# Layer norms on ScalarE, gamma and beta on GpSimd, one normalisation of O per row block, and four split-probability buffers

## What was changed

Both norms become one ScalarE activation per 128 tokens, x times rs plus sh, where GpSimd computes sh = -mean x rs after the power. Gamma and beta of the second norm are then applied by two GpSimd passes over both token blocks at once. O is divided by the sums once for all eight heads of 128 tokens, and TensorE waits for it once in eight units. The split probabilities get a fourth buffer, and the later steps of the second norm each move by one.

```diff
 POW_2_AT = 28
-H_AT = 29
-H_HI_AT = 30
-H_LO_AT = 31
-TURN_H_AT = 32
+CENTRE_AT = 29
+AFFINE_AT = 30
+H_HI_AT = 31
+H_LO_AT = 32
+TURN_H_AT = 33
 ROUTE_AT = 36
...
         probs = [sb(f"probs{i}", [P, KEYS], F32) for i in range(3)]
-        p_hl = [sb(f"p_hl{i}", [P, 2, KEYS], F16) for i in range(3)]
+        p_hl = [sb(f"p_hl{i}", [P, 2, KEYS], F16) for i in range(4)]
         pt = sb("pt", [P, 4, 2 * KB, P], F16)
         sums = sb("sums", [P, 2 * UNITS], F32)
-        inv_sum = sb("inv_sum", [P, 2, 4], F32)
+        inv_sum = sb("inv_sum", [P, 2, HEADS], F32)
         o_sb = sb("o_sb", [P, INNER], F32)
...
             return (E, n == 1) if n < 2 else ((n - 2) // 2, n % 2 == 1)
+
+        def spread(ap, shape, axis):
+            return ap.unsqueeze(axis).broadcast_to(shape)
...
                 at_least(sp, pv_done, g - 3)
-                sp.dma_start_transpose(pt[:, g % 4, :, :], flat(p_hl[g % 3][:, :, :], "p a k -> p (a k)"))\
+                sp.dma_start_transpose(pt[:, g % 4, :, :], flat(p_hl[g % 4][:, :, :], "p a k -> p (a k)"))\
                     .then_inc(p_turned[g % 4], 16)
...
                 g.tensor_tensor(rs1[:, :], ve1[:, :], minus_half[:, :], ALU.pow).then_inc(rs1_ready, 1)
+                pool.wait_ge(rs1_ready, b + 1)
+                for i in range(TB):
+                    g.tensor_scalar(sh1[:, i:i + 1], mv1[:, i, 0:1], -1.0, rs1[:, i:i + 1], ALU.mult, ALU.mult).then_inc(sh1_ready, 1)
 
             def pow_2(b):
                 pool.wait_ge(ve2_ready, b + 1)
                 g.tensor_tensor(rs2[:, :], ve2[:, :], minus_half[:, :], ALU.pow).then_inc(rs2_ready, 1)
+                pool.wait_ge(rs2_ready, b + 1)
+                for i in range(TB):
+                    g.tensor_scalar(sh2[:, i:i + 1], mv2[:, i, 0:1], -1.0, rs2[:, i:i + 1], ALU.mult, ALU.mult).then_inc(sh2_ready, 1)
+
+            def affine(b):
+                if b == 0:
+                    pool.wait_ge(gamma_ready, 1)
+                    pool.wait_ge(beta_ready, 1)
+                pool.wait_ge(hc_ready, b * 2 + 2)
+                at_least(pool, h_lo_ready, b)
+                g.tensor_tensor(h[:, :, :], hc[:, :, :], spread(gamma_row[:, :], [P, TB, D], 1), ALU.mult).then_inc(h_scaled, 1)
+                pool.wait_ge(h_scaled, b + 1)
+                g.tensor_tensor(h[:, :, :], h[:, :, :], spread(beta_row[:, :], [P, TB, D], 1), ALU.add).then_inc(h_ready, 1)
 
             def probs_lo(u):
                 pool.wait_ge(p_hi_ready, u + 1)
-                g.tensor_tensor(p_hl[u % 3][:, 1, :], probs[u % 3][:, :], p_hl[u % 3][:, 0, :], ALU.subtract)\
+                g.tensor_tensor(p_hl[u % 4][:, 1, :], probs[u % 3][:, :], p_hl[u % 4][:, 0, :], ALU.subtract)\
                     .then_inc(p_lo_ready, 1)
...
                     pow_2(b)
+                if (b := due(s, AFFINE_AT)) is not None:
+                    affine(b)
                 for i in range(TB):
...
                 a_(row_scales[:, matrix(n)[0], :], TBK[:, 0:D], ACT.Copy).then_inc(rowscale_ready, 1)
+
+            def norm_x(b):
+                act.wait_ge(sh1_ready, b * 2 + 2)
+                at_least(act, f_full, front_done(b - 1, XT))
+                for i in range(TB):
+                    a_(x1[:, i, :], x_in[b % XRING][:, i, :], ACT.Identity, bias=sh1[:, i:i + 1], scale=rs1[:, i:i + 1])\
+                        .then_inc(x1_ready, 1)
+
+            def centre(b):
+                act.wait_ge(sh2_ready, b * 2 + 2)
+                at_least(act, h_scaled, b)
+                at_least(act, gate_ready, b * 2 - 2)
+                for i in range(TB):
+                    a_(hc[:, i, :], x2[b % 2][:, i, :], ACT.Identity, bias=sh2[:, i:i + 1], scale=rs2[:, i:i + 1])\
+                        .then_inc(hc_ready, 1)
...
                 act.wait_ge(probs_ready, u + 1)
-                if u >= 3:
-                    act.wait_ge(p_turned[(u - 3) % 4], 16 * ((u - 3) // 4 + 1))
-                a_(p_hl[u % 3][:, 0, :], probs[u % 3][:, :], ACT.Copy).then_inc(p_hi_ready, 1)
+                if u >= 4:
+                    act.wait_ge(p_turned[u % 4], 16 * (u // 4))
+                a_(p_hl[u % 4][:, 0, :], probs[u % 3][:, :], ACT.Copy).then_inc(p_hi_ready, 1)
 
             def o_hi(b, i):
-                act.wait_ge(normed, b * 4 + 2 * i + 2)
+                act.wait_ge(normed, b * 2 + i + 1)
                 at_least(act, o_turned, 16 * (b * 2 + i))
...
                 act.wait_ge(us_ready, b * 2 + j + 1)
+                at_least(act, h_scaled, b + 1)
                 a_(th[:, :, :], us[:, :, :], ACT.Tanh, scale=1.0 / HSCALE).then_inc(th_ready, 1)
...
                         o_hi(b, i)
+                if (b := due(s, NORM_X_AT)) is not None:
+                    norm_x(b)
+                if (b := due(s, CENTRE_AT)) is not None:
+                    centre(b)
                 if (b := due(s, H_HI_AT)) is not None:
...
                 dve.wait_ge(dve_step, step[0])
-
-            def spread(ap, shape, axis):
-                return ap.unsqueeze(axis).broadcast_to(shape)
...
                     v.bn_stats(st1[:, i, :], x_in[b % XRING][:, i, :]).then_inc(stats1, 1)
+                at_least(dve, sh1_ready, b * 2)
                 settle(stats1, b * 2 + 2)
                 for i in range(TB):
                     v.bn_aggr(mv1[:, i, :], st1[:, i, :]).then_inc(var1, 1)
                 dve.wait_ge(var1, b * 2 + 2)
                 v.scalar_tensor_tensor(ve1[:, :], mv1[:, :, 1], EPS, mv1[:, :, 1], ALU.add, ALU.max).then_inc(ve1_ready, 1)
-
-            def norm_x(b):
-                dve.wait_ge(rs1_ready, b + 1)
-                at_least(dve, f_full, front_done(b - 1, XT))
-                for i in range(TB):
-                    last = v.scalar_tensor_tensor(x1[:, i, :], x_in[b % XRING][:, i, :], mv1[:, i, 0:1],
-                                                  rs1[:, i:i + 1].broadcast_to([P, D]), ALU.subtract, ALU.mult)
-                last.then_inc(x1_ready, 1)
...
 
-                half, r = n % 2, n % 2
-                dve.wait_ge(pv_done, (n + 1) * 4)
-                v.reciprocal(inv_sum[:, r, :], sums[:, n * 4 % 32:n * 4 % 32 + 4]).then_inc(inv_ready, 1)
-                at_least(dve, o_lo_ready, n // 2)
+                dve.wait_ge(pv_done, (n + 1) * HEADS)
+                v.reciprocal(inv_sum[:, n % 2, :], sums[:, n * HEADS % 32:n * HEADS % 32 + HEADS]).then_inc(inv_ready, 1)
+                at_least(dve, o_lo_ready, n)
                 dve.wait_ge(inv_ready, n + 1)
-                cols = slice(half * 4 * DH, (half + 1) * 4 * DH)
-                v.tensor_tensor(o_sb[:, cols].rearrange("p (h d) -> p h d", h=4), O[:, cols].rearrange("p (h d) -> p h d", h=4),
-                                spread(inv_sum[:, r, :], [P, 4, DH], 2), ALU.mult).then_inc(normed, 1)
+                v.tensor_tensor(o_sb[:, :].rearrange("p (h d) -> p h d", h=HEADS), O[:, :].rearrange("p (h d) -> p h d", h=HEADS),
+                                spread(inv_sum[:, n % 2, :], [P, HEADS, DH], 2), ALU.mult).then_inc(normed, 1)
...
                 if i == 1:
+                    at_least(dve, sh2_ready, b * 2)
                     settle(stats2, b * 2 + 2)
                     for k in range(TB):
                         v.bn_aggr(mv2[:, k, :], st2[:, k, :]).then_inc(var2, 1)
                     dve.wait_ge(var2, b * 2 + 2)
                     v.scalar_tensor_tensor(ve2[:, :], mv2[:, :, 1], EPS * EPS / (1.0 + EPS), mv2[:, :, 1], ALU.add, ALU.max).then_inc(ve2_ready, 1)
-
-            def second_norm(b):
-                if b == 0:
-                    dve.wait_ge(gamma_ready, 1)
-                    dve.wait_ge(beta_ready, 1)
-                for i in range(TB):
-                    v.scalar_tensor_tensor(hc[:, i, :], x2[b % 2][:, i, :], mv2[:, i, 0:1], gamma_row[:, :],
-                                           ALU.subtract, ALU.mult).then_inc(hc_ready, 1)
-                dve.wait_ge(rs2_ready, b + 1)
-                at_least(dve, h_lo_ready, b)
-                dve.wait_ge(hc_ready, b * 2 + 2)
-                for i in range(TB):
-                    last = v.scalar_tensor_tensor(h[:, i, :], hc[:, i, :], rs2[:, i:i + 1], beta_row[:, :], ALU.mult, ALU.add)
-                last.then_inc(h_ready, 1)
...
                     maximum((s + 1) // 2)
-                if s % 4 == 0 and 0 <= (s - 8) // 4 < ALL_UNITS // 4:
-                    normalise((s - 8) // 4)
                 if (bj := front_due(s, FRONT_LO)) is not None:
...
                     shared_out(b)
+                if s % 8 == 4 and 0 <= (s - 12) // 8 < B * TB:
+                    normalise((s - 12) // 8)
                 if s in WEIGHT_AT:
...
                     stats_x(b)
-                if (b := due(s, NORM_X_AT)) is not None:
-                    norm_x(b)
                 for i in range(TB):
                     if (b := due(s, STATS_2_AT[i])) is not None:
                         stats_2(b, i)
-                if (b := due(s, H_AT)) is not None:
-                    second_norm(b)
```

(9 more changed lines are left out.)

## The computation

```python
def _layernorm(x, axis=-1, eps=1e-05):
    m = jnp.mean(x, axis=axis, keepdims=True)
    v = jnp.var(x, axis=axis, keepdims=True)
    return (x - m) / jnp.sqrt(v + eps)

# attention, x1 = _layernorm(x), x2 = ctx_1024
q1, k1, v1, k2, v2 = x1 @ Wq1, x1 @ Wk1, x1 @ Wv1, x2 @ Wk2, x2 @ Wv2   # split in 8 heads
k, v = jnp.concatenate([k1, k2], axis=1), jnp.concatenate([v1, v2], axis=1)
attn = jax.nn.softmax(jnp.einsum('bihd,bjhd->bhij', q1, k) * scale, axis=-1)
x = x + jnp.einsum('bhij,bjhd->bihd', attn, v).reshape(B, N1, h * d) @ Wo + bo
# feed forward, on _layernorm(x)
mu = jnp.mean(x, axis=-1, keepdims=True)
var = jnp.mean(jnp.square(x - mu), axis=-1, keepdims=True)
h = (x - mu) / jnp.sqrt(var + LN_EPS) * ln_gamma + ln_beta
shared_out = jax.nn.silu(jnp.einsum('btd,fd->btf', h, sw1)) @ sw2.T
probs = jax.nn.softmax(h @ router_w.T, axis=-1)
# each token's best expert, scaled by its probability, is added to shared_out and to x
```

## Where the time went without the edit

| What | Before |
|---|---|
| median of 3 runs | 927.2 us (925.68 to 929.51) |
| the profiled execution, its own time | 914.74 us |
| its span in the trace | 913.0 us |
| granted TensorE clock, mean | 0.921 |
| busy over the span: VectorE | 728.4 us (80%) |
| TensorE | 687.9 us (75%) |
| ScalarE | 543.5 us (60%) |
| GpSimd | 513.7 us (56%) |
| chain that ended last, by engine | VectorE 46%, TensorE 21%, DMA 10% |
| small GpSimd operations in 400 to 440 us | power of two columns 0.69 and 0.72 us, one of two columns in L505 0.25 us |

### Profiler output for the unedited kernel

How to read it: one execution, slowest core, us unless ns; L and a number is a source line. 1 busy time by engine, 2 the same in 40 slices (tenths; PEclk the granted TensorE clock), 3 DMA queues, 4 the chain that set the end, 5 groups by cost and what they waited for, 6 DMA issues and landing times.

```text
span 913.0 us, 22024 instructions
## 1 busy us (share of the span) xinstructions
PE 687.9 (75%) x7664; PEld 480.6 (53%) x7664; DVE 728.4 (80%) x1494; ACT 543.5 (60%) x1188; POOL 513.7 (56%) x494
## 2 busy tenths in 40 slices
PE   0788886979787978787978787878787745278884
PEld 0455554646564645564656565656565433256663
DVE  3787889797979797979798988899887944467775
ACT  1477776666666766666667776666676721144442
POOL 1055665667566666676757676666757753223333
PEclk9999998899889998999989998999999985599998
DMA  7379989697779786979787997879787851166762
GB/s 232 98 156 163 174 163 159 130 174 145 146 130 171 137 162 129 168 134 185 141 147 150 157 182 149 154 150 177 139 145 148 158 110 47 48 127 155 148 146 50
DMA packets 390773, 132.10 MB, mean 145 GB/s; under 512 B 364665, under 2 KB 382982, under 8 KB 390664
## 3 DMA queue, kind: packets, MB, share of 16 engines
q1 hardware_dynamic: 386232, 117.96, 69.2%
q0 software_dynamic: 4432, 12.72, 4.0%
HBM read 26.26 MB, written 15.76 MB: 46 GB/s over the span
## 4 chain that ended last, share of the span: by engine, by line
DVE 46%; PE 21%; DMA 10%; issue 8%; SPq 8%; POOL 4%; ACT 2%; DVEq 0%; ACTq 0%; POOLq 0%
DVE neg_max L771 9%; PE FB L301 8%; DMA pt<-p_hl 6%; SPq L439 3%; DVE k_hl L767 3%; DVE th L806 3%; DVE gate L864 2%; DVE under L902 2%; DVE tern L915 2%; DMA k_hl<-rows 2%; POOL p_hl L482 2%; PE O L301 2%; PE TBK L301 2%; PE TBK L1187 2%; DVE h L812 2%
## 5 line engine op out<-in xcount | busy, mean ns | idle before, releaser
L482 POOL TENSOR_TENSOR p_hl<-probs,p_hl 128x512 f16<-128x512 f32 x256 | 300.3, 1176 | 224.4 <-ACT p_hl L621 223.0
L614 ACT ACTIVATE probs<-S,neg_max 128x512 f32<-128x512 f32 x256 | 174.9, 683 | 48.5 <-DVE neg_max L771 47.3
L621 ACT ACTIVATE p_hl<-probs 128x512 f16<-128x512 f32 x256 | 160.4, 627 | 48.8 <-DMA pt<-p_hl 48.0
L301 PE MATMUL FB<-xt,w_hl 128*128 128x256 f16 x768 | 113.1, 296 | 99.5 <-DVE v_hl L767 47.0
L771 DVE TENSOR_REDUCE neg_max<-S 128x2 f32<-128x1024 f32 x128 | 155.3, 1213 | 17.9 <-PE S L1129 17.9
L301 PE MATMUL O<-v_hl,pt 128*128 128x64 f16 x3072 | 129.8, 195 | 20.1 <-DMA pt<-p_hl 17.3
L301 PEld LDWEIGHTS O<-v_hl,pt 128*128 128x128 f16 x3072 | 121.6, 99 | 42.5 <-DMA pt<-p_hl 22.4
L301 PEld LDWEIGHTS FB<-xt,w_hl 128*128 128x128 f16 x768 | 73.1, 105 | 129.0 <-DVE v_hl L767 48.9
L1129 PE MATMUL S<-k_hl,q_hl 64*128 64x512 f16 x768 | 105.8, 381 | 0.6 <-ACT probs L614 0.5
L550 POOL DMA_INDIRECT out<-x_in,slot_idx x39 | 37.9, 973 | 78.5 <-DVE x_in L1031 75.3
L609 ACT ACTIVATE v_hl<-FB 128x512 f16<-128x512 f32 x64 | 38.0, 593 | 55.7 <-PE FB L301 55.7
(11 more groups left out here) (173 smaller groups left out, 1564.1 us busy)
## 6 DMA issues: line engine op xcount, KB each, us to landing
w_raw<-in_L_ffn_expert_w SPq DMA_DIRECT2D x16, 512.0 KB, 4.5
k_hl<-rows SPq DMA_DIRECT2D x39, 132.0 KB, 2.3
x_in<-in_x SPq DMA_DIRECT2D x16, 256.0 KB, 3.1
c_in<-in_ctx SPq DMA_DIRECT2D x16, 256.0 KB, 3.4
pt<-p_hl SPq DMA_TRANSPOSE x256, 3.4
rows<-rec SPq DMA_DIRECT2D x1, 2080.0 KB, 10.4
w_raw<-in_L_ffn_shared_w SPq DMA_DIRECT2D x2, 512.0 KB, 6.0
k_hl<-rows SPq DMA_TRANSPOSE x39, 3.1
```

The source lines that it names most:

```text
L301: last = nc.tensor.matmul(o, l, r, start=(start and n == 0), stop=(n == len(terms_) - 1))
L482: g.tensor_tensor(p_hl[u % 3][:, 1, :], probs[u % 3][:, :], p_hl[u % 3][:, 0, :], ALU.subtract)\
L614: a_(probs[u % 3][:, :], S2[u // 2 % 2][:, u % 2, :], ACT.Exp, bias=neg_max[:, u // 2 % 4, u % 2:u % 2 + 1], accum_out=sums[:, u % 32:u % ...
L621: a_(p_hl[u % 3][:, 0, :], probs[u % 3][:, :], ACT.Copy).then_inc(p_hi_ready, 1)
```

## Timing with the edit

Faster: a run takes 5.2% less time than it did.

| What | Before | After |
|---|---|---|
| median of the runs compared | 926.44 us (4 runs) | 870.29 us (868.78 to 871.85, 4 runs) |
| ratio, 95% interval | | 0.948 (0.942 to 0.954) |
| the profiled execution | 914.74 us | 870.99 us |
| span in the trace | 913.0 us | 869.3 us |
| busy: VectorE | 728.4 us | 692.3 us |

The kernel became faster by 5.2%. The kernel before took 916 to 926 us in the median from one set of runs to the next, so runs of different sets are compared by their ratio to the kernel before in the same set. The ratios compare fast runs alone, as some executions of the same kernel are slower. By the ratio the gain is some 48 us; the two medians in the table differ by 56 us and the two profiled executions by 44.

The account below looks back on a forecast made before the run. The prediction took VectorE to pace the attention stage, busy for 87.4 of 100 us. It counted on 2.5 us per block, 16 x 2.5 = 40 us, and nothing in the expert stage: 927 - 40 = 887, stated as 888, between 863 and 920.

Parts of the forecast that it names:

- VectorE sets the pace: Attention stage: VectorE, busy for 87.4 of 100 us, is the pacing engine, ahead of TensorE's 82.4.
- The fourth buffer has no price, since ScalarE is not the pacing engine: Split probabilities in attention: the buffer removes some of ScalarE's 48 us wait for the transposes, counted as no gain.
- 5 to 6 us per sequence leave VectorE: Attention, per sequence of 43 us: norms 4.4 us, O normalisation 0.5 us, perhaps half of 3.1 us waiting for O.
- The added work: Attention, per sequence: ScalarE gains four 256-column passes, 1.5 us; GpSimd two 512-column passes and four tiny products, 3.6 us.
- TensorE and the DMA come next: Attention stage: after VectorE, TensorE at 82% and the DMA at 81% limit, so not all 5.5 us come back.
- The prediction's road to a slower kernel: Attention: GpSimd delays low halves, ScalarE stalls; net loss 1.5 us per sequence, about 951 us; chance of over 0.5% slower 0.10.
- stall before the new shifts: Attention: ScalarE waiting in front of the new shifts, part of the feared net loss of 1.5 us per sequence.
- Half of the relief comes back, 40 us: Attention stage: of 5.5 us relief per sequence, 2.5 us is gained, 16 x 2.5 = 40 us in all.

## Looking back

### Why the prediction was right in its number and wrong on where the time comes from

It forecast 888 us, between 863 and 920; the kernel took 870. The main cause of the outcome: two paths paced the attention stage by turns, VectorE with its wait for the O products, and the loop in which ScalarE waits for a free buffer of split probabilities, which only a transpose behind GpSimd frees. No part of the change pays much alone, because the other path takes over; together they shorten both. With the norms moved alone the time fell by 1.1%, with the single normalisation of O alone by 0.3%, which is within the noise, with the fourth buffer alone by 0.5%. O and the buffer together, one for each path, took 3.4%, and all three 5.2%. Taken out of the full change one at a time, the buffer is worth 3.1%, O 1.8% and the norms 1.8%. The last two are known to about 1% either way.

- **VectorE sets the pace.** Right for the kernel before: it held 46% of the chain of waits. It was half of the story, as moving the norms alone showed: VectorE's share fell to 17%, ScalarE's wait for the transposes grew from 48 to 79 us, and the time fell by 1.1% only.
- **The fourth buffer has no price, since ScalarE is not the pacing engine.** This is the step that failed. ScalarE's wait was part of the second path, and it became the limit as soon as VectorE was relieved: with the norms moved and O normalised at once, but three buffers, ScalarE waited 75 us there and the kernel took 0.979 of the time before; the buffer cut the wait to 21.5 us and the ratio to 0.948. The Trainium skill (Perfetto Trace Analysis, Optimization Strategy) says that a gap which repeats on the engine that should be saturated can mean that there are too few buffers for the next tile. ScalarE, busy for 64% of the span with three buffers, was not the fullest engine, but its gap was of this kind: the 60 waits before its rounding with three buffers became 21 with the fourth.
- **5 to 6 us per sequence leave VectorE.** Its own terms, 4.4 and 0.5 us of work and half of 3.1 us of waiting for the O products, add up to 6.5, so the sum was off. With the norms moved and O normalised at once, but three buffers, VectorE's busy time fell by 66 us, 4.1 per sequence, and the wait for the O products by 51 of 55, 3.2 per sequence: less work than forecast, but nearly the whole wait and not half of it. With four buffers the busy time fell by 36 us only, as small instructions with two SBUF inputs took longer beside GpSimd's: the one that subtracts the largest logit went from 0.34 to 1.14 us in the mean.
- **The added work.** GpSimd's 3.6 us per sequence were right: two passes of 1.27 and four products of 0.27 us. ScalarE's four passes were put at 1.5 us and measured 2.4: 256 columns took 592 ns, nearly the 624 ns of a plain copy of 512. The Trainium skill (ScalarE: Activation LUTs, "What ACT_TABLE_LOAD costs") gives 186 ns plus 0.833 ns per column, and 93 ns more for each per-partition operand; that makes 585 ns with scale and bias, an estimate by that page, and the trace agrees.
- **TensorE and the DMA come next.** GpSimd came next: 27% of the chain where it had 4%. The prediction's road to a slower kernel, GpSimd holding the low halves back behind its gamma and beta passes, is real in part: ScalarE's wait for the low halves before its exponent rose from 0.4 to 23.3 us. With these passes left out, gamma and beta not applied, the kernel took 834 us, ratio 0.905: the passes cost 4.3%, nearly all of their 40.5 us on GpSimd. With them ScalarE stands still for 2.2 us per sequence until the second norm is done, and without them not at all; in the kernel before it stood there for 3.4 us, waiting for VectorE. Its stall before the new shifts, also feared, was 0.4 us per sequence in the steady part.
- **Half of the relief comes back, 40 us.** 48 us came. That the number was near is in part luck: the parts that the prediction priced, the norms and O without the buffer, took 2.1%, some 19 us. The buffer's gain of 3.1% was missing from its sum, and so was the passes' cost of 4.3%.

What stays open: whether VectorE's longer small instructions cost time. Taking the second SBUF input from one of them moved the delay to the next instruction, and the time did not change. The runs without the passes hint that the cost is small: with three buffers, where VectorE was as busy with the passes as without (662.9 and 663.5 us), the passes cost 4.1%; with four, where VectorE was busy for 25 us more with them, 4.3%, and each ratio is known to some 0.7%. The single normalisation of O also moved behind other jobs in VectorE's step, and no run took the two apart. Nor did a run keep the passes' waits without the passes.

### What to carry to other kernels

An engine that leads the chain hides the loop that comes next. Before pricing relief, look for large waits on the other engines that are for a free buffer (here 48 us of ScalarE on a transpose), and give that buffer in the same change; judge the parts together, since alone each can read as nothing. Work moved to an engine that looks idle on average can cost nearly its full length (here 38 to 40 of 40.5 us), as it stands in order, ahead of something that others wait for.

### What the runs showed of the hardware

A VectorE instruction of two SBUF inputs can wait out more than one GpSimd instruction: the first of two such instructions over eight columns took 3.00 us, to the end of two passes of GpSimd that ran without a gap, where the longest in the kernel before was 1.13 us and the mean 0.34. With the norms moved but three buffers, where GpSimd has more gaps, the same instruction stayed at 0.22 to 0.23 us, and with its first input from PSUM it took 0.22 us in the busy kernel too, while the next instruction with two SBUF inputs rose from 0.16 to 1.95 us. The Trainium skill (SBUF — State Buffer, "SBUF: two separate sides") says that VectorE operations with two SBUF inputs and GpSimd operations that read SBUF lock a port pair for a whole instruction, and the other blocks. The traces agree, with one thing on top: VectorE did not get in between two passes in a row. They show the delay and that it takes two SBUF inputs; that a port pair is its cause is the page's account, and no run here shows it by itself.
